# A third place for states in a selective scan, and sums of products three states later

## The diff under test

States get three places, used in the order 0, 1, 2, 0, 1, 2, 0, 1 in a group. Places 0 and 1 are the two that were there. Place 2 is, in a block group, the decay slots of state P, which go unused there as P's decays lie in PSUM; in a group without a block it is `u_b`, which only block groups fill. `STATES_LATER` says how many states before it used the same place: 2, 2, 5, 3, 3, 3, 3, 3. A scan waits for the product of that state. `LAG` goes from 2 to 3, so TensorE adds a product to its sum one state later. ScalarE gets one more wait, once, in the first group without a block.

```diff
--- before.py
+++ after.py
@@ -53,7 +53,10 @@
     FINAL_OF = {u: f for f, u in enumerate(ADD_IN)}
 
     RING = 4
-    LAG = 2
+    LAG = 3
+
+    STATE_AT = [i % 3 for i in range(SG)]
+    STATES_LATER = [min(d for d in range(1, SG + 1) if STATE_AT[i - d] == STATE_AT[i]) for i in range(SG)]
     CG = SG // 2
     N_SUM = SG
 
@@ -246,6 +249,11 @@
 
         products = take((RING + 1) * NH * L, "p (n h t) -> p n h t", n=RING + 1, h=NH)
         u_b = products[:, RING]
+
+        def state_of(block, i):
+            if STATE_AT[i] < 2:
+                return states[:, STATE_AT[i], :, :]
+            return decay[:, NH * P_AT:NH * P_AT + NH, :] if block else u_b
         w1_stage = products.rearrange("p n h t -> p (n h t)")
         b1_block = take(HT)
         x_block = take(BT)
@@ -708,7 +716,7 @@
                     pool.wait_ge(s["y_summed"], n + (i + 1))
                     pool.wait_ge(s["scanned"], n * 2 + (SCANS + 2 * i + 2))
                     nc.gpsimd.tensor_tensor(
-                        products[:, i % RING, :, :], states[:, i % 2, :, :],
+                        products[:, i % RING, :, :], state_of(blocks, i),
                         c_rows[:, i // CG, i % CG, :].unsqueeze(1).broadcast_to((P, NH, L)),
                         ALU.mult).then_inc(s["product_ready"], 1)
                     if blocks and i == 1:
@@ -1006,6 +1014,10 @@
                             q_decay_to_psum(*before)
                         if KIND[block][i] == "P" or (KIND[block][i] == "Q" and h) or (first and i == 0):
                             continue
+                        if block_before and not block and (i, h) == (P_AT, 0):
+
+                            act.wait_ge(s["product_ready"], u * SG + 2 * CG - (SG - 1 - max(
+                                k for k in range(SG) if STATE_AT[k] == 2)))
                         group_decay(b, g, slot, i, h)
                     if i in E_AT[block] and not first:
                         group_diag(b, g, i)
@@ -1249,19 +1261,19 @@
                             h = 0 if bank == first else 1
                             vector.tensor_tensor(ps[bank][:], uflat[:, ds(slot + h * L, L)], ps[new][:],
                                                  ALU.mult).then_inc(s["u_b_multiplied"], 1)
-                    dve.wait_ge(s["product_ready"], n0 + (i + 1 + 2 * CG - 2))
+                    dve.wait_ge(s["product_ready"], n0 + (i + 1 + 2 * CG - STATES_LATER[i]))
                     for h, bank in enumerate((first, second)):
                         m = 2 * i + h
                         if KIND[block][i] == "P":
                             dve.wait_ge(s["u_b_pooled"], u + 1)
                             dve.wait_ge(s["p_decay_ready"], u * NH + (h + 1))
-                            vector.tensor_tensor_scan(states[:, i % 2, h, :], ps[bank][:], u_b[:, h, :], 0.0,
+                            vector.tensor_tensor_scan(state_of(block, i)[:, h, :], ps[bank][:], u_b[:, h, :], 0.0,
                                                       ALU.mult, ALU.add).then_inc(s["scanned"], 1)
                             continue
                         if KIND[block][i] == "Q" and h:
                             dve.wait_ge(s["u_q_pooled"], u + 1)
                             dve.wait_ge(s["q_decay_ready"], u + 1)
-                            vector.tensor_tensor_scan(states[:, i % 2, h, :], ps[bank][:], u_q, 0.0, ALU.mult, ALU.add
+                            vector.tensor_tensor_scan(state_of(block, i)[:, h, :], ps[bank][:], u_q, 0.0, ALU.mult, ALU.add
                                                       ).then_inc(s["scanned"], 1)
                             continue
                         dve.wait_ge(s["decay_ready"],
@@ -1272,7 +1284,7 @@
                         else:
                             dve.wait_ge(s["u_b_filled"],
                                         states_to(u, [n * NH for n in NE], block, E_AT[block].index(i) * NH + h + 1))
-                        vector.tensor_tensor_scan(states[:, i % 2, h, :], decay[:, m, :], ps[bank][:], 0.0,
+                        vector.tensor_tensor_scan(state_of(block, i)[:, h, :], decay[:, m, :], ps[bank][:], 0.0,
                                               ALU.mult, ALU.add).then_inc(s["scanned"], 1)
                     if last is not None and i == 2:
                         gate_y(last)
@@ -1579,8 +1591,8 @@
                     ins.then_inc(s["block_made"], 1)
 
             OPEN_AT, PROJECT_AT, REOPEN_AT = 3, 4, 7
-            SUM_AT = {0: (-2,), 1: (-1,), 2: (0,), 3: (1,), 4: (2,), 5: (3,), 6: (4,), 7: (5,)}
-            HEAD_SUM_AT = {0: (-2,), 1: (-1,), 3: (0,), 4: (1,), 5: (2,), 6: (3, 4), 7: (5,)}
+            SUM_AT = {i: (i - LAG,) for i in range(SG)}
+            HEAD_SUM_AT = {0: (-3, -2), 1: (-1,), 3: (0,), 4: (1,), 5: (2,), 6: (3,), 7: (4,)}
             TILES_AT = {0: (0, 1), 1: (2, 3)}
             OUT_AT = {3: (0,), 4: (1,)}
             NEXT_X_AT, SHARED_OUT_AT, NEXT_SHARED_AT = 6, 1, 7
```

## What the kernel has to compute

```python
def step(state, inp):
    x_t, dt_t, B_t, C_t = inp
    dA = jnp.exp(dt_t[:, :, None] * A[None])
    state = state * dA + (dt_t * x_t)[:, :, None] * B_t[:, None, :]
    y_t = jnp.einsum('bds,bs->bd', state, C_t)
    return (state, y_t)
_, ys = lax.scan(step, state0, xs)          # 512 steps, for 8 sequences
# beside it: two shared and eight routed experts per token (top 2), then
x = x + s * silu(u + h_s + h_r)
```

## The kernel as it stood

| what | value |
|---|---|
| time, median of 3 (lowest to highest) | 1768.24 us (1761.63 to 1771.18) |
| the profiled execution: its time, its span | 1764.14 us, 1762.4 us |
| VectorE (DVE) busy | 1602.0 us, 91% |
| TensorE (PE) matmul busy | 1549.5 us, 88% |
| GpSimd (POOL) busy | 1487.3 us, 84% |
| ScalarE (ACT) busy | 1402.0 us, 80% |
| 640 to 840 us, of 200: DVE, PE, POOL, ACT busy | 189.63, 187.40, 186.70, 162.55 |
| 1440 to 1640 us, of 200: DVE, PE, POOL, ACT busy | 190.03, 181.88, 182.67, 171.54 |

### One profiled run, no edit

One profiled execution on the slowest core, in us unless ns is written; L12 is line 12 of the kernel. 1 busy time (PEld: TensorE's weight loads), 2 busy tenths in 40 slices (PEclk: granted clock), 3 DMA queues, 4 the chain that ended last, 5 costly groups with the idle time before them and its releaser, 6 DMA issues. The chain is left out here.

```text
span 1762.4 us, 43563 instructions
## 1 busy us (share of the span) xinstructions
PE 1549.5 (88%) x13334; PEld 799.8 (45%) x13334; DVE 1602.0 (91%) x1778; ACT 1402.0 (80%) x2641; POOL 1487.3 (84%) x757
## 2 busy tenths in 40 slices
PE   5784489999999999999999999988898988999888
PEld 5332254444444544444444444444443444444444
DVE  7888489999999999999999999999998999999987
ACT  4898478887888888887888788888888788888882
POOL 1355489998999999999999899989998899989976
PEclk8897699999999999999999999999999999999999
DMA  8767555676676875686667757666456464664633
GB/s 237 248 221 228 144 134 147 150 175 173 151 161 145 200 159 145 151 203 165 150 149 172 181 151 159 148 150 141 115 120 170 111 135 99 151 138 107 141 81 80
DMA packets 215321, 272.45 MB, mean 155 GB/s; under 512 B 27530, under 2 KB 106132, under 8 KB 215060
## 3 DMA queue, kind: packets, MB, share of 16 engines
q1 hardware_dynamic: 211124, 262.66, 61.6%
q0 software_dynamic: 4096, 8.40, 1.7%
HBM read 226.81 MB, written 43.93 MB: 154 GB/s over the span
## 5 line engine op out<-in xcount | busy, mean ns | idle before, releaser
L710 POOL TENSOR_TENSOR arena<-arena 128x1024 f32<-128x1024 f32 x512 | 1199.8, 2360 | 138.7 <-DVE arena L1275 114.6
L1275 DVE TENSOR_TENSOR_SCAN arena<-arena,ps 128x512 f32<-128x512 f32 x904 | 1045.2, 1204 | 91.3 <-POOL arena L710 57.2
L965 ACT ACTIVATE arena<-arena,neg_A 128x512 f32<-128x512 f32 (+1 forms) x904 | 605.5, 712 | 76.7 <-DVE arena L1275 73.9
L1498 PE MATMUL ps<-arena,ident 64*64 64x512 f32 x4096 | 557.0, 616 | 1.7 <-POOL arena L710 1.6
L1484 PE MATMUL ps<-arena 128*64 128x128 f32 x6912 | 469.4, 280 | 99.8 <-DVE arena L1275 96.9
L1484 PEld LDWEIGHTS ps<-arena 128*64 128x64 f32 x6912 | 374.1, 138 | 331.2 <-DVE arena L1275 179.7
L1250 DVE TENSOR_TENSOR ps<-arena,ps 128x512 f32<-128x512 f32 x472 | 301.3, 680 | 9.5 <-PE ps L1470 9.4
L972 ACT ACTIVATE arena<-ident,b_turned 128x128 f32<-128x128 f32 x864 | 272.9, 387 | 0.0
L1498 PEld LDWEIGHTS ps<-arena,ident 64*64 64x64 f32 x4096 | 107.6, 131 | 180.6 <-issue 173.7
L925 ACT ACTIVATE arena<-ps,arena 128x256 f32<-128x256 f32 x160 | 67.0, 470 | 118.8 <-PE ps L1568 118.8
L682 POOL DMA_INDIRECT x_rms_by_expert<-arena,slots x64 | 70.4, 1099 | 96.4 <-DMA x_rms_by_expert<-arena,slots 61.3
(11 more groups left out here) (171 smaller groups left out, 1138.2 us busy)
## 6 DMA issues: line engine op xcount, KB each, us to landing
arena<-c_scratch SPq DMA_DIRECT2D x128, 1024.0 KB
arena<-c_scratch SPq DMA_DIRECT2D x80, 256.0 KB, 6.4
arena<-w_routed_scaled SPq DMA_DIRECT2D x40, 256.0 KB
arena<-in_L_ffn_W_r_dram SPq DMA_DIRECT2D x40, 256.0 KB, 9.1
arena<-w_shared_tiles SPq DMA_DIRECT2D x128, 64.0 KB
x_rms_by_expert<-arena SPq DMA_DIRECT2D x1, 5120.0 KB, 28.1
arena<-x_rms_by_expert SPq DMA_DIRECT2D x40, 128.0 KB, 7.3
routed_by_expert<-arena SPq DMA_DIRECT2D x40, 128.0 KB, 8.8
```

The lines of the kernel that those rows point to most:

```text
L710: nc.gpsimd.tensor_tensor(products[:, i % RING, :, :], states[:, i % 2, :, :], c_rows[:, i // CG, i % CG, :].unsqueeze(1).broadcast_to((P, ...
L965: nc.scalar.activation(decay[:, 2 * i + h, :], dflat[:, ds(slot + h * L, L)], ACT.Exp, scale=aflat[:, ds(col, 1)]).then_inc(s["decay_ready ...
L1275: vector.tensor_tensor_scan(states[:, i % 2, h, :], decay[:, m, :], ps[bank][:], 0.0, ALU.mult, ALU.add).then_inc(s["scanned"], 1)
L1498: ins = mm(y_ps[r][HP * h:HP * h + HP, :], ident[q, q], products[q, slot, h, :], start=False, stop=False, skip_group_check=True)
```

## Timing with the edit

The edit saved 3.1% of the run time.

The kernel became faster: 1713.33 us, the median of four runs (1708.36 to 1715.87), against 1769.71 us for the kernel before in four runs (1761.63 to 1771.42). The ratio is 0.9686, 95% interval 0.9664 to 0.9709. The profiled execution took 1712.19 us, with a span of 1710.4 us.

What follows compares the result with a forecast made beforehand. VectorE was taken to set the pace, GpSimd close behind. 70% of 57.2 us of waits, 40 us, less 7 us given back, made 33 us: 1768 to 1735 us, range 1715 to 1760.

Steps and rivals of the forecast that it cites:

- Which waits bind: In block groups, scans wait for GpSimd's products behind u_b (0.54 us) and, at the seventh state, behind u_q (0.58 us).
- What causes the lateness: Two places let VectorE run only two states ahead; GpSimd's multiplications for u_b and u_q, 2.37 + 1.28 us, delay its products.
- How much comes back: Over the whole kernel, 40 us of VectorE's waits saved, 7 us given back: 33 us, 1768 to 1735.
- The share: 70% of VectorE's waits for GpSimd, 40 us, was counted on to come back.
- The base: VectorE's waits for GpSimd, 57.2 us in all, 27.6 of them between 300 and 1150 us.
- The give-back: 7 us of the saving lost to waits on PE (TensorE) and ScalarE that now end last.
- The seam between groups: At a group's first two states scans still look two products back; engines stay tied, so little comes back.
- The ring of four products: Strongest way to slower: GpSimd waits 1 us in each of 64 groups, about 1792 us; slower by over 0.5%: 0.07.
- VectorE's own work: In a block group, 8 x 2.33 of scans and seven multiplications of up to 0.68: at most 23.4 us.

## Review

### Why the direction was right and the size too small

**The cause.** The time fell because VectorE, the engine with the least to spare (1602.0 of 1762.4 us busy before), no longer stands waiting for GpSimd to empty a place for states: the waits that the trace puts down to GpSimd went from 57.2 to 10.6 us, and 10.9 us of the same waits that stood under ScalarE's name are gone. With the third place alone, and TensorE's sums as early as before, the kernel took 1714.86 us, against 1713.33 with the whole change and 1769.71 before. With the later sums alone it took 1767.18 us, ratio 0.9994 (0.9980 to 1.0009): they are worth nothing here that can be measured. With the whole change, and one state of each group (the seventh) made to wait two products back again, it took 1746.52 us: this one wait brought back 33 of the 56 us.

**Which waits bind (right).** The forecast named the scans of the fifth and the seventh state, late behind two multiplications that GpSimd inserts among its products. Both waits are gone, and a block group went from 23.60 to 22.49 us. One thing is to be added: they were not two costs but one. GpSimd's chain from the first product of a group to the fifth decides when the seventh state may begin; with only that wait put back, VectorE waited 1.24 us once, in place of 0.54 and 0.60, and the group took 23.59 us again.

**What causes the lateness (right in part).** With the two multiplications left out of the kernel before it took 1739.14 us, only 28 us less. Then the last state of a block group waited, 0.34 us: VectorE finishes a state that needs no multiplication in about 2.23 us, and GpSimd takes 2.36 for its product. Two places could not take up even that. The last 24 groups, in which GpSimd inserts nothing, say the same: there the waits of VectorE that the trace puts down to GpSimd were 14.7 us before and 1.1 after.

**How much comes back (the step that failed).** The sum was 70% of the 57.2 us that the trace named as VectorE waiting for GpSimd, 40 us, less 7 us for waits on TensorE and ScalarE that would end last instead: 33 us, 1735 us with a range of 1715 to 1760. It came to 56 us by the medians, 52.0 between the two profiled spans. By the names in the trace these are 46.6 us less for GpSimd, 10.9 less for ScalarE's decays and 6.3 less busy time of VectorE (1602.0 to 1595.7), against 7.5 more for TensorE and 5.0 more at the seam between groups: 51.3. Two terms of the sum were too small, and one held:

- The share. Of the 57.2 us, 46.6 came back, 81% and not 70%. Apart from the single longest wait (11.4 us before, 8.6 after), these waits went from 45.8 to 2.0 us, nearly all of them. The 70% had no row behind it.
- The base. The same waits also stood under another name: 10.9 us for ScalarE, which fell to nothing though the decays were made as before. Two lines of VectorE's timeline before, from two groups, show the wait of the fifth state at the same length under the wrong name. In both, the product two back ends within 0.01 us of a decay that ScalarE makes for the next group, so the name is a toss-up:

```profile
313.11 2.33 DVE L1275 TENSOR_TENSOR_SCAN arena<-arena,ps 128x512 f32<-128x512 f32 x2 [0.54 <-ACT arena L965]
...
649.03 2.33 DVE L1275 TENSOR_TENSOR_SCAN arena<-arena,ps 128x512 f32<-128x512 f32 x2 [0.54 <-ACT arena L965]
```

  Counted by place, as scans that begin within 0.25 us of the end of the product whose place they take, after a wait of at least 0.1 us, the waits were 72.1 us before (105 of them) and 15.8 after (35). And a scan that waits loses its overlap with the one before, about 0.09 us, which no list of waits holds: the states around the first wait became 0.64 us shorter, for a wait of 0.54. In the block groups VectorE's busy time fell by 5.0 us for the same work, beside 33.9 us of idle time; together these are the 38.9 us that the block groups gained.
- The give-back held for TensorE: waits on it rose from 18.0 + 9.4 to 23.0 + 11.9 us, 7.5 us, about the 7 that were forecast for TensorE and ScalarE together; nothing went to ScalarE.

**The seam between groups (right in the main).** The first two states of a group still look two products back, and the forecast was that little would come back there. It was 0.2 us at the first state of most block groups, 5.2 us in 27 waits (0.2 us in one before): little, but the sum held nothing for it.

**The ring of four products (the danger that came small).** The way to a slower time was that sums a state later would make GpSimd wait for a place for its products. GpSimd's waits for TensorE's sums went from 0.4 to 13.4 us in four waits, the longest 5.3, and its waits for VectorE from 114.6 to 59.1. The later sums do cause the 13.4: with them alone it was 16.7 us, and with the third place alone no such wait is listed. But the third place alone took the same time within the noise, so they cost nothing that can be measured. In the steady block groups GpSimd now stands still for 0.32 us in 22.49 and VectorE for 0.20. So VectorE's own work there is 22.29 us, where the forecast put it at no more than 23.4, and GpSimd's is 22.17: the two are nearly level. By this estimate a fourth place, which was not tried, could give back little in such a group.

**Do the two engines slow each other?** They did not, though both now run nearly without a gap: between 440 and 640 us GpSimd was busy 194.08 of 200 us (185.22 before) and VectorE 196.83 (189.79), and a scan took 1203 ns (1204 before), a product 2364 (2360). In the kernel after, scans that ran wholly beside a GpSimd multiplication took 1197 ns in the median (636 of them), those clear of any such 1195 (27). The Trainium skill, page SBUF — State Buffer, section Who interferes with whom, says that a VectorE instruction with at most one input in SBUF, outside the modes that use both ports, does not contend with GpSimd. The trace agrees: every scan and multiplication in these groups has one input in PSUM.

### What to carry to other kernels

When a producer and a consumer are nearly equally fast, with work of uneven length between them, a buffer more can be worth the whole of the waits between them; look for it in memory that lies unused in that stage, and before it is sized, follow the slower side's unbroken chain, since several small waits may be portions of one lateness. Count such waits by the place in the program where they recur, not by the engine that the trace names, and add the overlap that is lost at each. Where a change has two parts, run each alone: here the one that looked like a companion was worth nothing that could be measured.

### What was not expected of the hardware

- A wait costs VectorE more than the idle time shown: back-to-back scans overlap by about 0.09 us (one takes 1.20 us, two 2.32, four 4.55), and a wait of 0.54 us cost 0.64.
- A waiting scan started 0.13 to 0.23 us after the product's end: 0.21 with one wait put back (718.40 to 718.61), 0.13 without the inserted multiplications (715.13 to 715.26). This adds to GpSimd's 2.36 us behind VectorE's 2.23, so here two places were not enough even where nothing was inserted: the wait was 0.34 us.
